# Conv attention block on one core: projection by split factors, its halves moved, one reduce per softmax fold

## The chip, the cores and the metric

The kernel runs on 1 core of one Trainium2 chip. The metric is the device time of one execution in microseconds (us), lower is better. The kernel before takes 4827.65 us, the median of three runs (4823.2 to 4829.28). The profile shows one execution of it.

## The reference, cut to what matters

Input x is (2, 256, 256, 256), as image, row, column, channel, float32. It is normalised by groups (32 groups of 8 channels over a whole image). Then comes an outlook attention with a 3 x 3 window and stride 2, 8 heads of 32 channels:

```python
pooled = mean of 2 x 2 pixels                       # 128 x 128 places, 256 channels
a = softmax((pooled @ attn_w.T + attn_b) * scale)   # per place and head: 9 x 9, over the last axis
v = for each of the 9 window positions p: x at p @ conv_w[p]        # 256 -> 256
o = a @ v                                           # per place and head: 9 x 9 times 9 x 32
y = fold(o)                                         # add the 9 results onto the 256 x 256 pixels
out = x + (y @ proj_w.T + proj_b)                   # 256 -> 256
```

Everything is float32, and so is the output.

## The kernel before, in words

**Statistics.** In the first tenth of the span VectorE takes the group statistics of both images (`image_stats`, L606), while SyncE's queue (SP) loads x. The weights are loaded and split in this time: a convolution weight w is kept as a rounded part `wvh` (type float32r) and the rest `wvl`, so that a product of float32 precision becomes three float32r products: low x high, high x low, high x high (`product`, L418).

**Steps.** Then follow 256 steps t, one for each column of 128 places (2 pixel columns) of each image; `run` (L84) writes out the first and the last and loops over the others. Each engine has its own list of work for a step, in a fixed order, and is a software pipeline: while step t combines, TensorE makes v for t+2 and the logits for t+3. A semaphore holds each piece until its inputs are there and its buffer is free. What one step does, by engine:

- TensorE (step at L495): `combine(t, 0..3)` (L457), 80 float32 products of 126 rows into two banks of `psc` in turn; `project(t-1, 0)` (L473); `transpose_slab(t+4)`; `logits(t+3)`; `v_group(t+2, 0)` and `(.., 1)` (L432; 12 and 6 products, 256 wide); `project(t-1, 1)`; `v_group(t+2, 2..4)` (6 products each, 512 wide). The five groups alternate between the two banks of `psv`, so group i waits until ScalarE's `v_out(., i-2)` has copied the bank out. A half of the projection, `project(t, h)`, is 4 float32 products 256 wide (L479); a float32 product stands in the profile as two records.
- VectorE (L725): `y_out(t, 0..3)` adds and copies the banks of `psc` into `y3` (L712, L713); `x_lo(t+3)` (L662) makes the low part of x; `res_add(t-1, 0)` (L721) adds a projected half onto the residual; `softmax_in(t+3)`: bias (L670), the maximum over 9 values by four folds (L673 to L679), subtraction (L681); `res_add(t-1, 1)`; `softmax_out(t+3)`: the sum by four folds (L687 to L693), reciprocal (L695), multiplication (L697).
- ScalarE (L584): `x_hi(t+3)` (L547), `move_v(t+1)` for half of the groups (5 transfers, L231), `pool_out(t+4)` (L577), `v_out(t+2, 0)` (two copies, L558), `exp(t+3)` (L570), `v_out(t+2, 1)` (one copy, L558), `v_out(t+2, 2..4)` (L562, L564).
- GpSimd (POOL, L382): `load_res(t)` (L362), which waits until `store_res(t-2)` has landed; `less_mean(t+4)` (L336); `sum_slab(t+5)` (L347, L349); `load_slab(t+6)` (L342), which waits for the transposes of slab t+4; then it waits for both halves of `res_add(t-1)`, runs `bias_res(t)` (L369) and issues `store_res(t-1)` (L380).
- SP (L306): `store_probs(t+2)`, which waits for the softmax; `move_v(t+1)` for the other half; `load_x(t+5)`, which waits for `x_lo(t+3)`; `load_probs(t+2)`, 14 small transfers.

The softmax has two buffers `tl`; `y3` has two, with three columns each.

## Time and profile before

| | |
|---|---|
| median of three runs | 4827.65 us |
| the profiled execution's own time | 4829.09 us |
| its span, first to last instruction | 4827.5 us |
| busy share of the span: TensorE, VectorE, GpSimd, ScalarE | 89%, 87%, 50%, 34% |
| transfers | 1180 MB, 245 GB/s on average |
| mean granted TensorE clock | 0.997 of 2.4 GHz |

Busy time of TensorE is summed over instructions that overlap, so it doesn't tell how near its peak it is; the starts of its products do. A start minus the start of the one before is the time that a product took of the stream. A note in brackets at the end of a timeline row says how long the engine stood idle before it, and what ended that.

### The profile page before, as it was taken

What the parts mean: (1) busy time and instruction counts of PE and PEld (TensorE: products, weight loads), DVE (VectorE), ACT (ScalarE), POOL (GpSimd) and SP (SyncE); (2) the same over time, 40 slices, a digit from 0 to 9 for tenths busy, and PEclk for the clock granted to TensorE, in tenths of its full rate; (3) what the DMA queues carried; (4) which work ended last, traced back from release to release, by engine and by line L of the source; (5) the groups of instructions that cost most, each with busy time, mean ns of one, the idle gap of its engine ahead of it and who ended that gap; (6) DMA issues with size and microseconds to landing.
All of it is one profiled execution on the core that took longest, in us unless ns stands there. A gap on an engine that the chain in (4) does not pass through costs nothing.

```text
span 4827.5 us, 149590 instructions
## 1 busy us (share of the span) xinstructions
PE 4295.0 (89%) x56848; PEld 3586.0 (74%) x56848; DVE 4199.2 (87%) x6996; ACT 1629.6 (34%) x3334; POOL 2392.1 (50%) x1807
## 2 busy tenths in 40 slices
PE   0001999999999999999999999999999999999998
PEld 0001788888888888888888888888888888888886
DVE  7988788888888998888898888889888888888995
ACT  0000333333333333333333333333333333333332
POOL 0001455555555555555555555555555555555553
PEclk9999999999999999999999999999999999999999
DMA  9794888888888888888888888888888888888885
GB/s 362 304 356 180 231 245 240 241 241 240 243 241 234 243 240 240 241 244 238 242 240 242 237 240 243 237 240 242 240 242 236 241 240 241 240 246 235 242 241 170
DMA packets 1000848, 1180.41 MB, mean 245 GB/s; under 512 B 416580, under 2 KB 863944, under 8 KB 995784
## 3 DMA queue, kind: packets, MB, share of 16 engines
q1 hardware_dynamic: 715400, 607.59, 42.1%
q0 software_dynamic: 110656, 402.70, 25.4%
q10 hardware_dynamic: 174080, 160.50, 14.5%
q8 instruction: 462, 7.57, 0.7%
q14 instruction: 250, 2.05, 0.1%
HBM read 627.02 MB, written 220.18 MB: 175 GB/s over the span
## 4 chain that ended last, share of the span: by engine, by line
PE 77%; DVE 13%; DMA 5%; issue 4%; ACT 1%; DVEq 0%; SPq 0%; ACTq 0%; POOL 0%
PE psv L426 30%; PE psc L468 19%; PE psp L479 16%; PE psl L452 10%; DMA agvg<-in_x 4%; DVE xl L662 3%; DVE y L713 2%; DVE res L612 2%; PE psx L488 1%; DVE slab L612 1%; DVE tl L681 1%; DVE tl L670 1%; DVE res L721 1%; DVE slab L619 1%; ACT vtok L558 0%
## 5 line engine op out<-in xcount | busy, mean ns | idle before, releaser
L426 PE MATMUL psv<-wvh,xl 128*128 128x256 f32 (+1 forms) x3072 | 1158.5, 377 | 24.8 <-ACT vtok L558 23.3
L468 PE MATMUL psc<-agvg 126*32 126x78 f32 x40960 | 1115.0, 252 | 37.0 <-issue 20.1
L468 PEld LDWEIGHTS psc<-agvg 126*32 126x32 f32 x40960 | 987.8, 112 | 193.9 <-issue 117.1
L369 POOL TENSOR_TENSOR res<-res,pb 128x1024 f32<-128x1024 f32 (+1 forms) x256 | 637.9, 2492 | 879.8 <-DVE res L721 871.1
L426 PE MATMUL psv<-wvh,xh 128*128 128x256 f32 (+1 forms) x3072 | 1037.3, 338 | 0.0
L426 PE MATMUL psv<-wvl,xh 128*128 128x256 f32 (+1 forms) x3072 | 1037.0, 338 | 0.0
L479 PE MATMUL psp<-wp,y 128*128 128x256 f32 x4096 | 995.0, 386 | 4.2 <-DVE res L721 4.0
L662 DVE TENSOR_TENSOR xl<-xraw,xh 128x1024 fp32r<-128x1024 f32 x256 | 937.2, 3661 | 4.5 <-ACT xh L547 4.5
L479 PEld LDWEIGHTS psp<-wp,y 128*128 128x128 f32 x4096 | 737.1, 189 | 130.4 <-issue 48.9
L362 POOL DMA_DIRECT2D res<-in_x x254 | 183.5, 722 | 1027.9 <-DMA out_y<-res 1004.5
L426 PEld LDWEIGHTS psv<-wvh,xl 128*128 128x128 f32 x3072 | 579.7, 189 | 147.8 <-ACT vtok L558 67.2
L577 ACT ACTIVATE pooled<-psx,pbias,pscale 128x128 f32<-128x128 f32 x512 | 206.2, 453 | 1290.3 <-PE psx L488 1001.2
L426 PEld LDWEIGHTS psv<-wvl,xh 128*128 128x128 f32 x3072 | 579.6, 189 | 79.3
L426 PEld LDWEIGHTS psv<-wvh,xh 128*128 128x128 f32 x3072 | 578.4, 188 | 68.0
L452 PE MATMUL psl<-wa,pooled 128*128 128x324 f32 x2048 | 602.8, 437 | 0.0
L712 DVE TENSOR_TENSOR y<-psc,y 128x156 f32<-128x156 f32 x1016 | 297.6, 293 | 290.2 <-PE psc L468 267.4
L558 ACT ACTIVATE vtok<-psv,vscale 128x256 f32<-128x256 f32 x768 | 331.4, 466 | 615.6 <-PE psv L426 615.6
L336 POOL TENSOR_TENSOR xraw<-xraw,gmean 128x1024 f32<-128x1024 f32 x256 | 508.6, 1987 | 32.3 <-DMA xraw<-in_x 26.9
L562 ACT ACTIVATE vtok<-psv,vscale 128x256 f32<-128x256 f32 x768 | 364.1, 474 | 434.6 <-PE psv L426 433.0
L452 PEld LDWEIGHTS psl<-wa,pooled 128*128 128x128 f32 x2048 | 370.4, 191 | 127.4 <-issue 1.2
L713 DVE COPY y<-psc 128x312 f32<-128x312 f32 (+1 forms) x1024 | 428.9, 419 | 5.4 <-PE psc L468 5.4
L689 DVE TENSOR_TENSOR quart<-half 128x144 f32<-128x144 f32 x256 | 420.6, 1643 | 8.8
(70 smaller groups left out, 4433.7 us busy)
## 6 DMA issues: line engine op xcount, KB each, us to landing
agvg<-in_x SPq DMA_DIRECT2D x32, 4096.0 KB, 12.7
slab<-in_x POOLq DMA_DIRECT2D x256, 512.0 KB, 6.7
xraw<-in_x SPq DMA_DIRECT2D x512, 256.0 KB, 5.5
res<-in_x POOLq DMA_DIRECT2D x254, 512.0 KB, 7.1
out_y<-res POOLq DMA_DIRECT2D x254, 512.0 KB
agvg<-vtok ACTq DMA_DIRECT2D x1024, 126.0 KB
agvg<-vtok SPq DMA_DIRECT2D x1024, 126.0 KB
scr_probs<-tl SPq DMA_DIRECT2D x256, 324.0 KB
```

Of the source, the lines that this page charges most:

```text
L336: nc.gpsimd.tensor_tensor(cols, cols, mean, ALU.subtract).then_inc(s_xm, 1)
L369: nc.gpsimd.tensor_tensor(tile, tile, pb[:].unsqueeze(1).unsqueeze(1).broadcast_to([P, 2, n, C]), ALU.add).then_inc(s_rb, 1)
L426: last = nc.tensor.matmul(psv[:, bank, at * C:(at + n) * C], x_part[:, k, 2 * a + row, first:first + P], w_part[:, a, ki, kj].rearrange("p ...
L452: last = nc.tensor.matmul(psl[:, n, 0:NA // 2], pooled[:, k, a], wa[:, a, n * (NA // 2):(n + 1) * (NA // 2)], start=(a == 0), stop=(a == 1))
L468: last = nc.tensor.matmul(psc[part, s % 2, n // 4, 3 * GR * (g - g0):3 * GR * (g - g0 + 1)], vg[0:KP, k, g, n * HD:(n + 1) * HD], probs[:, n],
L479: last = nc.tensor.matmul(psp[:, n], y3[:, k, a, n, 1 + h * P:1 + (h + 1) * P], wp[:, a], start=(a == 0), stop=(a == 1))
L558: nc.scalar.activation(vtok[:, k, 3 * ki + 1], psv[:, bank, n * C:(n + 1) * C], ACT.Copy, scale=vscale[:, b, ki:ki + 1]).then_inc(s_vev, 1)
L562: nc.scalar.activation(vtok[:, k, 3 * ki + 2], psv[:, bank, 0:C], ACT.Copy, scale=vscale[:, b, ki:ki + 1]).then_inc(s_vev, 1)
L662: nc.vector.tensor_tensor(halves(xl, k), by_parity(k), halves(xh, k).bitcast(F32), ALU.subtract).then_inc(s_lo, 1)
L689: nc.vector.tensor_tensor(quart[:], half[:, 0:2], half[:, 2:4], ALU.add).then_inc(s_sm, 1)
L712: nc.vector.tensor_tensor(y3[:, k, :, 0, rows], y[:, :, 0], y3[:, 1 - k, :, 2, rows], ALU.add)
L713: nc.vector.tensor_copy(y3[:, k, :, 1:3, rows], y[:, :, 1:3]).then_inc(s_ye, 1)
```

## The change

1. `project` makes its product from split factors: `yh`, `yl` and `wph`, `wpl`, 12 float32r products (`column_products`) where 4 float32 ones stood. `wph` and `wpl` are made once, on ScalarE and GpSimd. `yh` and `yl` are made in every step, by `y_hi(t)` on ScalarE and `y_lo(t)` on VectorE, 1024 elements per partition each.
2. `project(t, 0)` stands in step t behind `v_group(t+2, 2)`; `project(t, 1)` in step t+1 behind the combine. `res_add` moves with them: `res_add(t-1, 1)` behind `x_lo`, `res_add(t, 0)` at the end of the step.
3. Each set of four folds of the softmax becomes one `tensor_reduce`; there is one `tl`; `softmax_out` follows `softmax_in` directly.
4. On ScalarE `exp(t+3)` stands behind `v_out(t+2, 1)`.
5. `y3` has one buffer of three columns, of which one is carried over; `y_out` waits for `y_lo(t-1)` and no longer for the projection.

```diff
-        wp = sb("wp", [P, 2, C])
+        wph = sb("wph", [P, 2, C], F32R)
+        wpl = sb("wpl", [P, 2, C], F32R)
-        tl = sb("tl", [P, 2, NA])
-        half = sb("half", [P, 4, NF])
-        quart = sb("quart", [P, 2, NF])
+        tl = sb("tl", [P, NA])
-        y3 = sb("y3", [P, 2, 2, 3, YR])
+        y3 = sb("y3", [P, 2, 3, YR])
+        yh = sb("yh", [P, 2, 2, 2 * P], F32R)
+        yl = sb("yl", [P, 2, 2, 2 * P], F32R)
...
+        def y_columns(t):
+
+            k = ring(t, 2)
+            return y3[:, :, 0:2 + k:1 + k, 1:1 + 2 * P]
...
+            pool.wait_ge(s_wph, 1)
+            nc.gpsimd.tensor_tensor(wpl[:], wpt, wph[:].bitcast(F32), ALU.subtract).then_inc(s_wpl, 1)
+            pool.wait_ge(s_wpl, 1)
+            nc.gpsimd.memset(y3[:], 0.0).then_inc(s_zero, 1)
...
+            def column_products(n, h, into):
+
+                terms = [(y_part, w_part, a) for a in range(2)
+                         for y_part, w_part in ((yl, wph), (yh, wpl), (yh, wph))]
+                for m, (y_part, w_part, a) in enumerate(terms):
+                    last = nc.tensor.matmul(psp[:, into], y_part[:, a, 1 - n, h * P:(h + 1) * P], w_part[:, a],
+                                            start=(m == 0), stop=(m == len(terms) - 1))
+                return last
+
             def project(t, h):
-                k = ring(t, 2)
-                wait(pe, s_ye, lin(t, 4, 4))
+                wait(pe, s_yl, lin(t, 1, 1))
                 wait(pe, s_ra, lin(t, 2, h))
                 for n in range(2):
-                    for a in range(2):
-                        last = nc.tensor.matmul(psp[:, n], y3[:, k, a, n, 1 + h * P:1 + (h + 1) * P], wp[:, a],
-                                                start=(a == 0), stop=(a == 1))
+                    last = column_products(n, h, n)
                 last.then_inc(s_pj, 1)
...
-                here, ahead = present(t), present(t + 2)
+                here, ahead, behind = present(t), present(t + 2), present(t + -1)
                 if here:
                     combine(t, 0)
                     combine(t, 1)
                     combine(t, 2)
                     combine(t, 3)
-                if present(t + -1):
-                    project(t + -1, 0)
+                if behind:
+                    project(t + -1, 1)
                 if present(t + 4):
                     transpose_slab(t + 4)
                 if present(t + 3):
@@ -508,20 +530,18 @@
                 if ahead:
                     v_group(t + 2, 0)
                     v_group(t + 2, 1)
-                if present(t + -1):
-                    project(t + -1, 1)
+                    v_group(t + 2, 2)
+                if here:
+                    project(t, 0)
                 if ahead:
-                    v_group(t + 2, 2)
                     v_group(t + 2, 3)
                     v_group(t + 2, 4)
 
             run(pe, step)
-            pe.wait_ge(s_ye, 4 * NT)
+            pe.wait_ge(s_yl, NT + 1)
             pe.wait_ge(s_ra, 2 * NT)
             for h in range(2):
-                for a in range(2):
-                    last = nc.tensor.matmul(psp[:, h], y3[:, 1, a, 2, 1 + h * P:1 + (h + 1) * P], wp[:, a],
-                                            start=(a == 0), stop=(a == 1))
+                last = column_products(0, h, h)
             last.then_inc(s_pj, 1)
...
+            act.wait_ge(s_w4, 16)
+            nc.scalar.activation(wph[:], wpt, ACT.Copy).then_inc(s_wph, 1)
...
+            def y_hi(t):
+                wait(act, s_pj, lin(t, 2))
+                wait(act, s_ye, lin(t, 4, 4))
+                nc.scalar.activation(yh[:], y_columns(t), ACT.Copy).then_inc(s_yh, 1)
+
             act.wait_ge(s_ps, 3)
             act.wait_ge(s_zero, ZEROED)
 
             def step(t):
-                ahead = present(t + 2)
+                here, ahead = present(t), present(t + 2)
                 if present(t + 3):
                     x_hi(t + 3)
                 if present(t + 1):
                     move_v(act, t + 1, NG // 2, NG)
+                if here:
+                    y_hi(t)
                 if present(t + 4):
                     pool_out(t + 4)
                 if ahead:
                     v_out(t + 2, 0)
+                    v_out(t + 2, 1)
                 if present(t + 3):
                     exp(t + 3)
                 if ahead:
-                    v_out(t + 2, 1)
                     v_out(t + 2, 2)
                     v_out(t + 2, 3)
                     v_out(t + 2, 4)
 
             run(act, step)
+            act.wait_ge(s_pj, 2 * NT)
+            nc.scalar.activation(yh[:, :, 1], y3[:, :, 1, 1:1 + 2 * P], ACT.Copy).then_inc(s_yh, 1)
...
-                lg = tl[:, k].rearrange("p (q f) -> p q f", q=Q)
+                lg = tl[:].rearrange("p (q f) -> p q f", q=Q)
                 wait(dve, s_l, lin(t, 1, 1))
-                wait(dve, s_as, lin(t, 16, -16))
-                nc.vector.tensor_tensor(tl[:, k].rearrange("p (a f) -> p a f", a=2), psl[:, :, 0:NA // 2],
+                wait(dve, s_as, lin(t, 16))
+                nc.vector.tensor_tensor(tl[:].rearrange("p (a f) -> p a f", a=2), psl[:, :, 0:NA // 2],
                                         ab[:].rearrange("p (a f) -> p a f", a=2), ALU.add).then_inc(s_sm, 1)
                 dve.wait_ge(s_sm, lin(t, SM, 1))
-                nc.vector.tensor_tensor(half[:], lg[:, 0:4], lg[:, 4:8], ALU.max).then_inc(s_sm, 1)
+                nc.vector.tensor_reduce(one[:, 0], lg.rearrange("p q f -> p f q"), AX.X, ALU.max).then_inc(s_sm, 1)
                 dve.wait_ge(s_sm, lin(t, SM, 2))
-                nc.vector.tensor_tensor(quart[:], half[:, 0:2], half[:, 2:4], ALU.max).then_inc(s_sm, 1)
-                dve.wait_ge(s_sm, lin(t, SM, 3))
-                nc.vector.tensor_tensor(one[:, 0], quart[:, 0], quart[:, 1], ALU.max).then_inc(s_sm, 1)
+                nc.vector.tensor_tensor(lg, lg, over_q(one[:, 0]), ALU.subtract).then_inc(s_sm, 1)
+
+            def softmax_out(t):
+                k = ring(t, 2)
+                e = tl[:].rearrange("p (q f) -> p q f", q=Q)
+                wait(dve, s_exp, lin(t, 1, 1))
+                nc.vector.tensor_reduce(one[:, 1], e.rearrange("p q f -> p f q"), AX.X, ALU.add).then_inc(s_sm, 1)
                 dve.wait_ge(s_sm, lin(t, SM, 4))
-                nc.vector.tensor_tensor(one[:, 1], one[:, 0], lg[:, 8], ALU.max).then_inc(s_sm, 1)
+                nc.vector.reciprocal(one[:, 2], one[:, 1]).then_inc(s_sm, 1)
                 dve.wait_ge(s_sm, lin(t, SM, 5))
-                nc.vector.tensor_tensor(lg, lg, over_q(one[:, 1]), ALU.subtract).then_inc(s_sm, 1)
-
-            def softmax_out(t):
-                k = ring(t, 2)
-                e = tl[:, k].rearrange("p (q f) -> p q f", q=Q)
-                wait(dve, s_exp, lin(t, 1, 1))
-                nc.vector.tensor_tensor(half[:], e[:, 0:4], e[:, 4:8], ALU.add).then_inc(s_sm, 1)
-                dve.wait_ge(s_sm, lin(t, SM, 7))
-                nc.vector.tensor_tensor(quart[:], half[:, 0:2], half[:, 2:4], ALU.add).then_inc(s_sm, 1)
-                dve.wait_ge(s_sm, lin(t, SM, 8))
-                nc.vector.tensor_tensor(one[:, 0], quart[:, 0], quart[:, 1], ALU.add).then_inc(s_sm, 1)
-                dve.wait_ge(s_sm, lin(t, SM, 9))
-                nc.vector.tensor_tensor(one[:, 1], one[:, 0], e[:, 8], ALU.add).then_inc(s_sm, 1)
-                dve.wait_ge(s_sm, lin(t, SM, 10))
-                nc.vector.reciprocal(one[:, 2], one[:, 1]).then_inc(s_sm, 1)
-                dve.wait_ge(s_sm, lin(t, SM, 11))
                 nc.vector.tensor_tensor(e, e, over_q(one[:, 2]), ALU.mult).then_inc(s_sm, 1)
 
             def y_out(t, s):
@@ -703,14 +722,16 @@
                 y = psc[:, s % 2, :, 0:3 * n].rearrange("p a (r j) -> p a j r", j=3)
                 wait(dve, s_c, lin(t, 4, s + 1))
                 if s == 0:
-                    wait(dve, s_pj, lin(t, 2, -2))
                     wait(dve, s_ye, lin(t, 4))
-                if is_first(t):
-                    if image(t):
-                        nc.vector.tensor_copy(y3[:, k, :, 0, rows], y3[:, 1 - k, :, 2, rows])
-                else:
-                    nc.vector.tensor_tensor(y3[:, k, :, 0, rows], y[:, :, 0], y3[:, 1 - k, :, 2, rows], ALU.add)
-                nc.vector.tensor_copy(y3[:, k, :, 1:3, rows], y[:, :, 1:3]).then_inc(s_ye, 1)
+                    wait(dve, s_yl, lin(t, 1))
+
+                if not is_first(t):
+                    nc.vector.tensor_tensor(y3[:, :, 1 + k, rows], y[:, :, 0], y3[:, :, 1 + k, rows], ALU.add)
+                nc.vector.tensor_copy(y3[:, :, 0:3 - k:2 - k, rows], y[:, :, 1:3]).then_inc(s_ye, 1)
+
+            def y_lo(t):
+                wait(dve, s_yh, lin(t, 1, 1))
+                nc.vector.tensor_tensor(yl[:], y_columns(t), yh[:].bitcast(F32), ALU.subtract).then_inc(s_yl, 1)
 
             def res_add(t, h):
                 k = ring(t, 2)
@@ -732,15 +753,19 @@
                 if present(t + 3):
                     x_lo(t + 3)
                 if behind:
-                    res_add(t + -1, 0)
+                    res_add(t + -1, 1)
+                if here:
+                    y_lo(t)
                 if present(t + 3):
                     softmax_in(t + 3)
-                if behind:
-                    res_add(t + -1, 1)
-                if present(t + 3):
                     softmax_out(t + 3)
+                if here:
+                    res_add(t, 0)
 
             run(dve, step)
+            dve.wait_ge(s_yh, NT + 1)
+            nc.vector.tensor_tensor(yl[:, :, 1], y3[:, :, 1, 1:1 + 2 * P], yh[:, :, 1].bitcast(F32),
+                                    ALU.subtract).then_inc(s_yl, 1)
             dve.wait_ge(s_rb, NT + 1)
             dve.wait_ge(s_pj, 2 * NT + 1)
             nc.vector.tensor_tensor(res[:, 0, :, 0:C], psp[:], res[:, 0, :, 0:C], ALU.add).then_inc(s_ra, 1)
```

## Rows read from the trace of the kernel before

**Rows 1.** The chain that ended last, shares of the span by engine.

```profile
PE 77%; DVE 13%; DMA 5%; issue 4%; ACT 1%; DVEq 0%; SPq 0%; ACTq 0%; POOL 0%
```

**Rows 2.** Line L662: duration ns min/median/max, first and last start us.

```profile
L662 DVE TENSOR_TENSOR xl<-xraw,xh x256: 1215/3904/4891, 454.1 to 4757.3; 128x1024 fp32r<-128x1024 f32 x128
```

**Rows 3.** Timeline of TensorE, one step: start us, duration us, engine, instruction.

```profile
3008.28 4.40 PE L468 MATMUL psc<-agvg 126*32 126x78 f32 x160
...
3018.02 0.28 PE L426 MATMUL psv<-wvl,xh 128*128 128x256 f32 x1
...
3018.85 0.28 PE L426 MATMUL psv<-wvh,xh 128*128 128x256 f32 x1
...
3020.92 0.40 PE L426 MATMUL psv<-wvl,xh 128*128 128x512 f32 x1
...
3022.11 0.50 PE L426 MATMUL psv<-wvh,xl 128*128 128x512 f32 x1
3022.45 0.40 PE L426 MATMUL psv<-wvl,xh 128*128 128x512 f32 x1
...
3024.77 0.40 PE L426 MATMUL psv<-wvh,xh 128*128 128x512 f32 x1
```

**Rows 4.** Timeline of ScalarE and its queue, the same step.

```profile
3009.12 1.21 ACT L547 ACTIVATE xh<-xraw 128x1024 fp32r<-128x1024 f32 x1
3009.26 5.25 ACTq L231 DMA_DIRECT2D agvg<-vtok  x5
3014.87 0.81 ACT L577 ACTIVATE pooled<-psx,pbias,pscale 128x128 f32<-128x128 f32 x2 [4.54 <-PE psx L488]
3018.46 0.84 ACT L558 ACTIVATE vtok<-psv,vscale 128x256 f32<-128x256 f32 x2 [2.78 <-PE psv L426]
3020.94 0.75 ACT L570 ACTIVATE tl<-tl 128x648 f32<-128x648 f32 x1 [1.65 <-DVE tl L681]
3021.60 0.46 ACT L558 ACTIVATE vtok<-psv,vscale 128x256 f32<-128x256 f32 x1
```

**Rows 5.** Who waited for whom: us in total, times, longest us.

```profile
PEld psv L426 <- ACT vtok L558: 67.2, 116, 5.6
...
PE psv L426 <- ACT vtok L558: 23.3, 36, 5.1
```

**Rows 6.** Timeline of VectorE, the same step.

```profile
3009.74 0.32 DVE L712 TENSOR_TENSOR y<-psc,y 128x156 f32<-128x156 f32 x1
...
3013.22 4.11 DVE L662 TENSOR_TENSOR xl<-xraw,xh 128x1024 fp32r<-128x1024 f32 x1
...
3017.85 0.82 DVE L670 TENSOR_TENSOR tl<-psl,ab 128x648 f32<-128x648 f32 x1
...
3020.08 0.83 DVE L681 TENSOR_TENSOR tl<-tl,one 128x648 f32<-128x648 f32 x1
...
3021.72 2.66 DVE L687 TENSOR_TENSOR half<-tl 128x288 f32<-128x288 f32 x1
...
3025.29 0.60 DVE L695 RECIPROCAL one<-one 128x72 f32<-128x72 f32 x1
3025.93 0.83 DVE L697 TENSOR_TENSOR tl<-tl,one 128x648 f32<-128x648 f32 x1
```

**Rows 7.** Timeline of GpSimd, the same step; idle before in brackets.

```profile
3012.29 0.72 POOL L362 DMA_DIRECT2D res<-in_x  x1 [4.08 <-DMA out_y<-res]
...
3014.96 1.27 POOL L347 TENSOR_TENSOR slab<-slab 128x512 f32<-128x512 f32 x1
...
3021.67 2.39 POOL L369 TENSOR_TENSOR res<-res,pb 128x1024 f32<-128x1024 f32 x1 [3.07 <-DVE res L721]
```

**Rows 8.** Timeline of VectorE and GpSimd in another step.

```profile
3861.10 0.72 POOL L362 DMA_DIRECT2D res<-in_x  x1 [4.74 <-DMA out_y<-res]
...
3861.33 4.80 DVE L662 TENSOR_TENSOR xl<-xraw,xh 128x1024 fp32r<-128x1024 f32 x1
```

**Rows 9.** Transfers by issuing line: count, KB each, us to landing.

```profile
slab<-in_x POOLq DMA_DIRECT2D x256, 512.0 KB, 6.7
```

More of the change, by code:

```diff
@@ L9 @@
 ACT = mybir.ActivationFunctionType
+AX = mybir.AxisListType
 B, H, W, C = 2, 256, 256, 256
@@ L28 @@
 AD = 16 * (GT + 1)
-SM = 12
+SM = 6
 SCR = 128 * 664
@@ L32 @@
 KJ_AT = (1, 2, 0)
-W_DMAS = 6
+W_DMAS = 5
 ZEROED = 7
@@ L142, in build @@
             "p (a i j c) -> p a i j c", a=2, i=3, j=3)
-        avgm = half[:].rearrange("p q f -> p (q f)")[:, 0:P]
+        avgm = one[:].rearrange("p q f -> p (q f)")[:, 0:P]
+        wpt = vtok[:, 2, 5:7].rearrange("p q c -> p (q c)").rearrange("p (a c) -> p a c", a=2)
         slabf = slab[:].rearrange("p k e f -> p (k e f)")
@@ L152, in build @@
         NS = B * (C + 1)
-        tlf = tl[:].rearrange("p k f -> p (k f)")
-        mean_c, rstd_c = (tlf[:, n * NS:(n + 1) * NS].rearrange("p (b c) -> p b c", b=B) for n in range(2))
+        vtf = vtok[:, 2].rearrange("p q c -> p (q c)")
+        mean_c, rstd_c = (vtf[:, n * NS:(n + 1) * NS].rearrange("p (b c) -> p b c", b=B) for n in range(2))
         psv = ps("psv", [P, 2, 512])
@@ L168, in build @@
         s_wl = sem("s_conv_weights_lo")
+        s_w4 = sem("s_proj_weights")
+        s_wph = sem("s_proj_weights_hi")
+        s_wpl = sem("s_proj_weights_lo")
         s_zero = sem("s_zeroed")
@@ L197, in build @@
         s_ye = sem("s_y_evacuated")
+        s_yh = sem("s_y_hi")
+        s_yl = sem("s_y_lo")
         s_pj = sem("s_projected")
@@ L274, in store_probs @@
                 dst = bass.AP(scr.tensor, ring(t, 3) * SCR + NA, [[NA, P], [1, NA]])
-                sp.dma_start(dst, tl[:, k]).then_inc(s_as, 16)
+                sp.dma_start(dst, tl[:]).then_inc(s_as, 16)
             def load_probs(t):
@@ L319, in _ @@
         def _(pool):
-            nc.gpsimd.memset(tlf[:, 0:2 * NS], 0.0).then_inc(s_zero, 1)
-            nc.gpsimd.memset(y3[:], 0.0).then_inc(s_zero, 1)
+            nc.gpsimd.memset(vtf[:, 0:2 * NS], 0.0).then_inc(s_zero, 1)
             nc.gpsimd.memset(vzero[:], 0.0).then_inc(s_zero, 1)
@@ L568, in exp @@
                 k = ring(t, 2)
-                wait(act, s_sm, lin(t, SM, 6))
-                nc.scalar.activation(tl[:, k], tl[:, k], ACT.Exp, scale=SCALE).then_inc(s_exp, 1)
+                wait(act, s_sm, lin(t, SM, 3))
+                nc.scalar.activation(tl[:], tl[:], ACT.Exp, scale=SCALE).then_inc(s_exp, 1)
             def pool_out(t):
@@ L691, in softmax_out @@
-                nc.vector.tensor_tensor(one[:, 0], quart[:, 0], quart[:, 1], ALU.add).then_inc(s_sm, 1)
-                dve.wait_ge(s_sm, lin(t, SM, 9))
-                nc.vector.tensor_tensor(one[:, 1], one[:, 0], e[:, 8], ALU.add).then_inc(s_sm, 1)
-                dve.wait_ge(s_sm, lin(t, SM, 10))
+                nc.vector.tensor_reduce(one[:, 1], e.rearrange("p q f -> p f q"), AX.X, ALU.add).then_inc(s_sm, 1)
+                dve.wait_ge(s_sm, lin(t, SM, 4))
                 nc.vector.reciprocal(one[:, 2], one[:, 1]).then_inc(s_sm, 1)
-                dve.wait_ge(s_sm, lin(t, SM, 11))
+                dve.wait_ge(s_sm, lin(t, SM, 5))
```

4 lines of the change are left out of this document (1 added, 3 removed).

## The prediction, made before the changed kernel was run

> **What bounds the kernel.** The chain of waits gives TensorE 77% of the span and no other engine more than 13% [rows 1]. One step (one output column pair, 256 of them) takes 16.88 us on average: 255 steps lie between the first and the last start of the same VectorE instruction [rows 2]. TensorE's timeline of one step, which begins at 3008.28, shows products back to back: a 256-wide one of split factors every 0.118 us (seven intervals from 3018.02 to 3018.85), a 512-wide one every 0.232 us (ten from 3022.45 to 3024.77). From 3018.85 to the second 512-wide product at 3020.92 lie one of the first kind, one of the second and the eight records of half a projection: 2.07 - 0.35 = 1.72 us, 0.215 us a record [rows 3]. So I cost by TensorE's stream, and ask of every other engine only whether it is late for it. All times "at x" below are us after a step's first combine product.
>
> **The change part by part.**
>
> (a) Projection. Eight records of 0.215 us become twelve 256-wide products of split factors, the kind of v_group 0: 1.72 - 1.42 = 0.30 us less, 512 times: **-156 us**. Bounds: nothing gained if the pitch of `psv` doesn't hold here (0); I take the pitch, as shapes and types are the same. The three last half products add and save under 1 us.
>
> (b) v_group 2 now follows v_group 1 at once. It writes the bank that `v_out(t+2, 0)` empties with two ScalarE copies. In the rows these run from 3018.46 to 3019.30, while group 1's last product starts at 3018.85 [rows 3, 4]: the next could start at 3018.97 and must wait to about 3019.35. Until now half a projection stood there and covered it; that cover is gone. Wait 0.38 us, and after such a wait the second product comes 0.34 us behind the first (3022.11, 3022.45) instead of 0.23 [rows 3]: 0.48 us a step, **+123 us**. Bounds 0.3 to 0.6 us (77 to 154).
>
> (c) `exp` moves behind `v_out(t+2, 1)`, so group 3 no longer waits for a copy queued behind it. The waits put 67.2 us in 116 waits on the weight loads and 23.3 us on the products [rows 5]; the stream loses the latter and about 0.1 us of restart per wait: **-35 us**, between 23 and 67.
>
> (d) VectorE. The four max folds lie between 3017.85+0.85 and 3020.08 (1.38 us), the four sum folds between 3021.72 and 3025.29 (3.57 us, 2.2 of them in which the first fold is held by POOL) [rows 6, 7]. Each set becomes one reduce over the same 648 elements. No row has a reduce; the nearest is the add L670 over 648, 0.82 us. Bounds: that row, and twice it (1.64), if the stride of 72 elements between the 9 values of an output halves the rate; I take 0.82, 0.85 with the semaphore, since the work per element is the same. Added is `y_lo`, of `x_lo`'s shape: 1.22 us alone, 4.89 at worst [rows 2]. VectorE isn't the bound, so all this counts only in the next two points. The Trainium skill (Advanced Engine Details and Errata, SBUF Cachelines) speaks against the fold: it wants two accesses in a 16-byte line, else there is a penalty, and here every access is in another line. By that the sum would be the third rival's; no row here shows it.
>
> (e) Group 4 now waits for `v_out(t+2, 2)`, behind `exp`, behind the softmax, behind `y_lo`. Walk it. ScalarE's transfer issues end at about 6.3 and `pool_out` starts at 6.6 [rows 4]; `y_hi` (1.2 us, as L547) comes first, done at 7.8 or later, and pushes `pool_out` to 8.6, well ahead of `v_out` at 9.9. POOL: the transposes were seen at 6.6 [rows 4], now 0.3 sooner; `load_slab` waits for them, takes about 0.6 us of register work (my estimate; at least 0) and 0.72 of issue, to 7.6; `bias_res` follows directly. Two-input VectorE work and POOL exclude each other: L662 in rows 6 lasts until 1.10 us after L347 ends [rows 7], and at 3861.33 it loses although only a POOL transfer issue (3861.10) was under way [rows 8]. So `bias_res` runs 7.65 to 10.05 (2.39 [rows 7]) and `y_lo` ends at 11.15. Project(t, 0) needs it at 12.1: hidden. Add 0.85, reduce 0.85, subtract to `exp` 0.86, `exp` to copy 0.66, two copies 0.84 [rows 4, 6]: bank free at 15.2. Group 4 would start at 10.57 - 0.30 + 0.12 + 0.48 + 1.39 + 1.42 + 1.39 = 15.07. So 0 to 0.25 us a step; I take 0.1: **+26 us**. If `res` lands late, `y_lo` gets ahead of `bias_res` and there is no wait.
>
> (f) Hidden: the split of the projection's weights on ScalarE and POOL (under the statistics, whose VectorE work both wait for), the dropped wait of `y_out`, and the single `tl` (probabilities are stored at the step's start, needed free at 11). SP: `store_probs` follows a softmax that ends some 1.5 us sooner, so `move_v`, `load_x` and `load_probs` behind it start sooner; no cost. The tail: `res_add(t, 0)` comes a step earlier, one split pair more: within 3 us.
>
> Sum: -156 + 123 - 35 + 26 = -42 us on the profiled execution's 4829.1 (span 4827.5; the median of the runs, 4827.65, is 1.4 lower): 4787, **I say 4786 us**, 16.7 us a step.
>
> **The rivals.**
>
> 1. *Slower: the last multiply of the softmax behind POOL's next step.* `exp` at 13.7, reduce at 14.45, reciprocal at 15.3, multiply (L697, two SBUF inputs) at 15.95 [rows 6]. POOL's store now goes out at 10.0, not 15.8. If it lands as fast as now (POOL sat 4.08 us after a 0.73 us issue [rows 7]), `load_res` is issued at 14.8 and holds POOL to the end of L347, 3.94 us later [rows 7]: the multiply ends at 19.4, `res_add` at 20.0, and `y_out(t+1, 0)`, due at 1.46 of the next step (18.2; [rows 6], 3009.74), is 1.9 us late; the combine runs out of banks. Price about 2 us a step in which it happens. Point: `load_res` before 16.0, that is a store in under 5.3 us. For it: 4.8 is the row. Against: the store now follows the slab's load by 3 us on the same queue instead of 6, amid the probabilities' small transfers; a load issued in that stretch takes 6.7 us [rows 9], which puts `load_res` at 17.3. It decides from 21 steps of 256 on. In half the steps: 4787 + 256 = 5043; in a fifth: 4889. Chance 0.24.
>
> 2. *Little: the locks fall badly, group 4 waits 0.25 us, and (b) is at its upper end.* 4787 + 38 + 31 = 4856; half of that 4820. Transfers crowd a shorter step too. Chance 0.13 within 10 us of no change, 0.04 beyond.
>
> 3. *Slower: the strided reduce at half rate.* 1.64 instead of 0.82 us moves group 4's bank by 0.8 us: 4787 + 0.8 x 256 = 4992; the multiply moves to 17.6, into POOL's path, for up to 5100. The page of the Trainium skill named in (d) would have it so. Chance 0.09.
>
> 4. *Faster: `y_lo` always first and the wait in (b) at its lower end.* 4787 - 26 - 46 = 4715; half of it, 4750, is likelier. Contained in the forecast's case.
>
> 5. *The change isn't what it says*: the products of split factors aren't at the 0.118 pitch with `wph` as moving operand. Then -156 falls to 0: 4943. Against: same types, same widths as L426. Chance 0.02 (with the slower ones).
>
> **How the numbers follow.** About 0.2% (10 us) is what a measurement here can tell from no change. Forecast's case, 4740 to 4818: 0.48. Within 10 us: 0.13. Slower: 0.24 + 0.09 + 0.04 + 0.02 = 0.39. As cases of both signs hold much, the forecast's own range is 4740 to 4818; the range that leaves out 2 in 10 goes on upward into rivals 1 and 3, to 5000.
>
> **What would show it.** Right: L479's successor at 0.118 us a product; a wait of TensorE for `v_out(.,0)` of about 0.4 us in nearly every step; none for the copy at group 3; some for the one behind `exp` at group 4; `y_lo` at 2 to 3.5 us in most steps; `x_lo` mostly near 1.2; reduces at 0.82; POOL's `load_res` starting after the multiply. Wrong: the multiply at 3 to 4 us and TensorE waiting in the combine for `y_out` (rival 1); reduces at 1.6 (rival 3); a step above 16.9 us.

## The result, and the profile after

The changed kernel takes 5074.91 us (median of 4 runs, 5050.2 to 5100.08), the kernel before 4826.26 us (median of 4 runs, 4823.2 to 4829.28): ratio 1.0512, 95% interval 1.0477 to 1.0548. It is 249 us slower. The forecast of 4786 us was on the wrong side, and the range, which ended at 5000, did not hold it. The profiled execution took 5050.2 us, with a span of 5048.6; it is the shortest of the four. Where the runs of one kernel lie more than 1.5% apart (e4 and e5 below), only the shortest of them is compared with other kernels.

The chain that ended last, as shares of the span by engine, is the counterpart of [rows 1]:

```profile
PE 29%; DVE 22%; issue 20%; ACTq 13%; ACT 12%; DMA 4%; DVEq 1%; SPq 0%; POOL 0%
```

TensorE had 77% of it and has 29%: the chain now goes through the softmax, the copies and the queues ("issue" is time in which an engine waited for nothing that the profile shows; ACTq and the like are an engine's queue of transfers). The two reduces and the multiply behind them, with `x_lo` and `y_lo`, by line (duration in ns, least, median and most, then first and last start in us; [rows 2] is the first one's counterpart):

```profile
L693 DVE TENSOR_TENSOR xl<-xraw,xh x256: 1212/1216/3722, 447.2 to 4975.3; 128x1024 fp32r<-128x1024 f32 x128
L704 DVE TENSOR_REDUCE one<-tl x256: 1320/1429/1479, 451.5 to 4981.4; 128x72 f32<-128x648 f32 x128
L712 DVE TENSOR_REDUCE one<-tl x256: 1337/1371/1471, 454.7 to 4984.5; 128x72 f32<-128x648 f32 x128
L716 DVE TENSOR_TENSOR tl<-tl,one x256: 832/834/4540, 456.7 to 4986.6; 128x648 f32<-128x648 f32 x128
L734 DVE TENSOR_TENSOR yl<-y,yh x256: 1206/3274/3931, 487.9 to 5022.4; 128x1024 fp32r<-128x1024 f32 x128
```

A step is now (4975.3 - 447.2) / 255 = 17.76 us, where it was 16.88. The reduces take 1.43 and 1.37 us where I had written 0.82, and the multiply, never over 0.84 before, goes up to 4.54. The groups by line (busy us, mean ns of one, idle time of the engine before them) give the totals:

```profile
L734 DVE TENSOR_TENSOR yl<-y,yh 128x1024 fp32r<-128x1024 f32 x256 | 749.0, 2926 | 207.3 <-ACT yh L606 206.9
L716 DVE TENSOR_TENSOR tl<-tl,one 128x648 f32<-128x648 f32 x256 | 372.8, 1456 | 8.8
```

The multiply loses 372.8 - 256 x 0.834 = 159 us to something: 52 of the 256 take over 1 us. Who waits for whom, the counterpart of [rows 5] (us in total, times, longest):

```profile
POOL res L378 <- DMA out_y<-res: 1586.4, 249, 8.6
...
PE psc L484 <- DVE y L730: 121.0, 51, 3.0
...
PE psv L442 <- ACT vtok L586: 102.1, 190, 1.6
PE psv L442 <- ACT vtok L580: 60.4, 256, 3.1
```

TensorE has three waits that it lacked or hardly had: for the copies of `v_out(.,0)` (L580, at group 2, all steps), for the copies of `v_out(.,2)` behind `exp` (L586, at group 4, 190 steps), and in the combine for `y_out` (L730, 51 steps). The timeline of an ordinary step, whose first combine product is at 2288.44, the counterpart of [rows 3, 4, 6] (start us, duration us; in brackets the idle time before it):

```profile
2298.31 1.21 ACT L580 ACTIVATE vtok<-psv,vscale 128x256 f32<-128x256 f32 x3 [1.19 <-PE psv L442]
...
2298.70 0.28 PE L442 MATMUL psv<-wvh,xh 128*128 128x256 f32 x1
...
2299.20 0.50 PE L442 MATMUL psv<-wvh,xl 128*128 128x512 f32 x1 [0.23 <-ACT vtok L580]
...
2299.54 0.39 PE L442 MATMUL psv<-wvl,xh 128*128 128x512 f32 x1
...
2300.51 1.43 DVE L704 TENSOR_REDUCE one<-tl 128x72 f32<-128x648 f32 x1
...
2300.70 0.28 PE L494 MATMUL psp<-wph,yl 128*128 128x256 f32 x1
...
2302.00 0.28 PE L494 MATMUL psp<-wph,yh 128*128 128x256 f32 x1
...
2302.84 0.75 ACT L592 ACTIVATE tl<-tl 128x648 f32<-128x648 f32 x1 [3.32 <-DVE tl L706]
...
2303.28 0.40 PE L442 MATMUL psv<-wvh,xh 128*128 128x512 f32 x1
2303.49 0.46 ACT L584 ACTIVATE vtok<-psv,vscale 128x256 f32<-128x256 f32 x1
...
2303.85 0.46 ACT L586 ACTIVATE vtok<-psv,vscale 128x256 f32<-128x256 f32 x1
...
2304.36 0.50 PE L442 MATMUL psv<-wvh,xl 128*128 128x512 f32 x1 [0.69 <-ACT vtok L586]
...
2304.70 0.39 PE L442 MATMUL psv<-wvl,xh 128*128 128x512 f32 x1
```

The projection runs at (2302.00 - 2300.70) / 11 = 0.118 us a product, as forecast. At group 2 the gaps are 0.50 and 0.34 us where 0.118 and 0.232 would do: 0.49 us lost. At group 4, 1.08 and 0.34 where 0.46 together would do: 0.96 us lost in this step. The copies that group 4 waits for start 0.65 us or more behind `exp`, and `exp` behind a reduce of 1.43. And one of the 51 steps in which the combine waits:

```profile
686.71 0.72 POOL L378 DMA_DIRECT2D res<-in_x  x1 [6.07 <-DMA out_y<-res]
...
686.97 4.39 DVE L716 TENSOR_TENSOR tl<-tl,one 128x648 f32<-128x648 f32 x1
687.28 2.57 PE L484 MATMUL psc<-agvg 126*32 126x78 f32 x96
...
690.74 1.21 POOL L365 TENSOR_TENSOR slab<-slab 128x256 f32<-128x256 f32 x1
691.28 0.68 DVE L742 TENSOR_TENSOR res<-psp,res 128x512 f32<-128x512 f32 x1
...
691.89 0.30 DVE L729 TENSOR_TENSOR y<-psc,y 128x156 f32<-128x156 f32 x1
...
692.63 2.18 PE L484 MATMUL psc<-agvg 126*32 126x78 f32 x60 [2.79 <-DVE y L730]
...
694.87 0.58 PE L494 MATMUL psp<-wph,yl 128*128 128x256 f32 x1
...
695.68 0.28 PE L494 MATMUL psp<-wph,yl 128*128 128x256 f32 x1
```

POOL issues `load_res` 0.26 us before the multiply starts; the multiply then lasts 4.39 us, until POOL is nearly through its own run of work; `res_add` and `y_out` come behind it, and TensorE stands 2.79 us with both banks full. That is the mechanism of the first rival.

How often this happens hangs on the order of the two. I set each of the 256 multiplies against the nearest issue of `load_res`. 59 start within 3.5 us behind one, and 52 of these are held; of the other 197 none is. In the median step the multiply starts 17.0 us after the step's first combine product and the issue 0.6 us behind it. But the issue varies: in 30 of 253 steps it comes before 17.0, in 4 before 15.95, where the forecast had the multiply. The 52 held multiplies form 21 rows of neighbouring steps. In 17 of the 21 the first of the row meets an issue that came at 16.1 to 16.9; a held multiply makes the next step's late (20.4 in the median), so that this one is caught too.

The clock granted to TensorE adds a little. Stretches of the same place (us in the stretch, busy time of each engine, granted clock, DMA share):

```profile
678.00:686.00 8.00, 7.27 (x45) 6.09 (x44) 7.12 (x5) 3.04 (x8) 2.63 (x2) 1.00 0.81 244
...
692.60:696.50 3.90, 3.87 (x74) 3.65 (x75) 2.63 (x7) 0.00 (x0) 0.00 (x0) 0.61 0.84 222
```

Behind the idle 2.79 us the granted clock is 0.61 for 3.9 us, a mean that holds both its levels, 1.2 and 2.4 GHz. Before the stall 96 records of the combine take 2.57 us, 0.027 each. Behind it the last 64 and three products of the projection take 695.68 - 692.63 = 3.05 us, where 64 x 0.027 + 3 x 0.118 = 2.08 would do: about 1 us more, an estimate from these rows. Over the span the granted clock is 0.986, and was 0.997 before; 1.1% of 5048.6 us is 56 us, an upper bound, as TensorE stands idle for part of the time.

**Where 249 us come from.** From the starts of TensorE's products I took the length of each block of 251 steps, before and after. A step went from 16.91 to 17.82 us: the projection gives back 0.62 (2 x 0.31) and group 3's wait 0.15; group 2's wait costs 0.49, group 4's 0.60, the combine 0.47 in the mean (its median is not longer: it is the collisions), which leaves about 0.1, nearly all of it in the projection's block right behind the combine, where the rows above show the lower clock. 0.91 x 255 = 232 us on a profiled run that is 221 us longer than the profiled one of before; 7 of the 11 us between are a loop that begins earlier (447.2 us, and 454.1 before, [rows 2]).

### The profile page after: what moved, and what is told of

Its sections match the earlier page's. It is cut to its first block, busy times and chain, and to the rows that moved or that the text cites. A ratio compares the mean times of both kernels' runs of the same rounds, so it can differ in the third digit from the quotient of the medians.

```text
span 5048.6 us, 151734 instructions
## 1 busy us (share of the span) xinstructions
PE 4263.6 (84%) x58900; PEld 3588.9 (71%) x58900; DVE 4082.4 (81%) x5713; ACT 1831.5 (36%) x3592; POOL 2280.4 (45%) x1808
## 4 chain that ended last, share of the span: by engine, by line
PE 29%; DVE 22%; issue 20%; ACTq 13%; ACT 12%; DMA 4%; DVEq 1%; SPq 0%; POOL 0%
ACTq L239 12%; PE psv L442 12%; PE psc L484 7%; PE psp L494 6%; DVE one L704 6%; ACT yh L606 4%; DMA agvg<-in_x 4%; DVE tl L706 3%; DVE tl L701 3%; DVE yl L734 3%; PE psl L468 3%; ACT xh L569 2%; ACT vtok L586 2%; DVE res L643 2%; DVE one L712 1%
## 5 line engine op out<-in xcount | busy, mean ns | idle before, releaser
L442 PE MATMUL psv<-wvh,xl 128*128 128x256 f32 (+1 forms) x3072 | 1145.7, 373 | 162.8 <-ACT vtok L586 102.1
L734 DVE TENSOR_TENSOR yl<-y,yh 128x1024 fp32r<-128x1024 f32 x256 | 749.0, 2926 | 207.3 <-ACT yh L606 206.9
L606 ACT ACTIVATE yh<-y 128x1024 fp32r<-128x1024 f32 x256 | 271.5, 1061 | 1347.5 <-PE psp L494 1072.1
L494 PE MATMUL psp<-wph,yl 128*128 128x256 f32 x2052 | 616.5, 300 | 11.5 <-DVE yl L734 9.1
L358 POOL DMA_DIRECT2D slab<-in_x x256 | 185.5, 725 | 942.9 <-PE psx L510 535.9
L494 PE MATMUL psp<-wpl,yh 128*128 128x256 f32 x2052 | 585.4, 285 | 1.4 <-issue 1.4
L494 PE MATMUL psp<-wph,yh 128*128 128x256 f32 x2052 | 584.5, 285 | 0.0
L712 DVE TENSOR_REDUCE one<-tl 128x72 f32<-128x648 f32 x256 | 353.2, 1380 | 208.8 <-ACT tl L592 208.8
L584 ACT ACTIVATE vtok<-psv,vscale 128x256 f32<-128x256 f32 x768 | 360.6, 470 | 317.0 <-PE psv L442 316.6
```

Of the source, the lines that this page charges most:

```text
L442: last = nc.tensor.matmul(psv[:, bank, at * C:(at + n) * C], x_part[:, k, 2 * a + row, first:first + P], w_part[:, a, ki, kj].rearrange("p ...
L494: last = nc.tensor.matmul(psp[:, into], y_part[:, a, 1 - n, h * P:(h + 1) * P], w_part[:, a], start=(m == 0), stop=(m == len(terms) - 1))
L584: nc.scalar.activation(vtok[:, k, 3 * ki + 2], psv[:, bank, 0:C], ACT.Copy, scale=vscale[:, b, ki:ki + 1]).then_inc(s_vev, 1)
L606: nc.scalar.activation(yh[:], y_columns(t), ACT.Copy).then_inc(s_yh, 1)
L712: nc.vector.tensor_reduce(one[:, 1], e.rearrange("p q f -> p f q"), AX.X, ALU.add).then_inc(s_sm, 1)
L734: nc.vector.tensor_tensor(yl[:], y_columns(t), yh[:].bitcast(F32), ALU.subtract).then_inc(s_yl, 1)
```

## The experiments

The two theories at issue. **A**: the reduces. Their stride makes them 1.4 us; this delays `exp`, so the copy that group 4 waits for, and it delays the multiply into POOL's path. **B**: the new order itself (waits at group 2 and 4, the early store) costs this whatever the reduces take.

Each edit is shown against the changed kernel (e9's too), cut to the lines that matter; semaphore updates, waits and counts that go with them are left out.

**e1, reduces over neighbours.** It leaves out the right sums: each fold takes nine neighbouring elements.

```diff
-nc.vector.tensor_reduce(one[:, 0], lg.rearrange("p q f -> p f q"), AX.X, ALU.max)
+nc.vector.tensor_reduce(one[:, 0], tl[:].rearrange("p (f q) -> p f q", q=Q), AX.X, ALU.max)
```

(and the same for the sum.)

> Both reduces read 9 neighbouring elements instead of 9 that lie 72 apart; each then folds the wrong nine, so maxima and sums are not the softmax's, and all instructions, waits and sizes stay. Theory (the stride halves the reduce's rate, 1.38 to 1.43 us instead of 0.82, and moves the bank of v_group 4): reduces at 0.82 to 0.85 us, the wait of v_group 4 falls from about 0.6 us a step to 0 to 0.25, the multiply comes 1.1 us earlier and collides with POOL in under 10% of the steps instead of 22%: 4790 to 4880 us. Rival (a reduce costs 1.4 us whatever it reads, or the time went elsewhere): reduces stay near 1.4, 5050 to 5100 us.

4805.43 us (ratio 0.995, 0.9934 to 0.9967), 269 less than the changed kernel. Both reduces, by line:

```profile
L704 DVE TENSOR_REDUCE one<-tl x256: 827/828/829, 452.2 to 4743.5; 128x72 f32<-128x648 f32 x128
L712 DVE TENSOR_REDUCE one<-tl x256: 827/828/830, 455.0 to 4746.1; 128x72 f32<-128x648 f32 x128
```

Nothing but the order in which two instructions read differs, and more than the whole loss is gone. The step is 16.88 us. The multiply starts at 15.93 after the step's first combine product, `load_res` at 17.97, and three multiplies are held instead of 52, though the issue of `load_res` varies as much as before (in 30 steps it comes before 17.0). So the stride is the cause of the whole loss; what the new order costs against the old one is measured in e8 and e10.

**e2, how near must the neighbours be.** Stride of 2 elements (8 bytes) in the max, 4 (16 bytes) in the sum; the folds again take other elements.

```diff
-nc.vector.tensor_reduce(one[:, 1], e.rearrange("p q f -> p f q"), AX.X, ALU.add)
+nc.vector.tensor_reduce(one[:, 1].rearrange("p (a b) -> p a b", b=4),
+                        tl[:].rearrange("p (a q b) -> p a b q", q=Q, b=4), AX.X, ALU.add)
```

> The maximum reads elements 2 apart (8 bytes), the sum elements 4 apart (16 bytes); again the wrong nine are folded. If two elements in each 16 bytes are enough for full rate, the maximum takes 0.82 us and the sum 1.4. If any stride costs, both take 1.4. If only long strides cost, both take 0.82.

One run, 4802.73 us. Both lines:

```profile
L704 DVE TENSOR_REDUCE one<-tl x256: 827/828/832, 452.9 to 4734.7; 128x72 f32<-128x648 f32 x128
L712 DVE TENSOR_REDUCE one<-tl x256: 1315/1326/1352, 455.4 to 4737.2; 128x72 f32<-128x648 f32 x128
```

8 bytes apart the reduce is at full rate, 16 bytes apart it isn't: 1.33 us, nearly what 288 bytes cost. The time lies among e1's (4798.17 to 4812.27) although the sum is slow: the multiply then starts at 16.4, and six are held. As far as one run tells, a slow sum by itself costs nothing here. The Trainium skill (Advanced Engine Details and Errata, SBUF Cachelines) asks for two accesses in a 16-byte line; these rows agree.

**e3, POOL held back.** Changed kernel, and POOL's step starts only when the last softmax is through.

```diff
 def step(t):
+    if present(t + 2):
+        wait(pool, s_sm, lin(t, SM, 3 * SM))
     if present(t):
         load_res(t)
```

> POOL begins step t (load_res, less_mean, sum_slab) only once softmax_out(t+2), the last multiply of step t-1, is done. Theory (in 22% of the steps the multiply stands behind POOL and the combine waits 2 to 3 us for y_out): multiply at 0.83 us in every step, TensorE's combine block back from 4.86 to 4.4 us on average, step 17.3: about 4930 us, 4910 to 4970. Rival (slow steps come from late transfers or the clock, and the multiply only stands beside them): 5040 to 5100.

4884.65 us (1.0124, 1.0105 to 1.0143): 190 less. The multiply is free of POOL in all steps:

```profile
L718 DVE TENSOR_TENSOR tl<-tl,one x256: 832/833/836, 457.8 to 4814.4; 128x648 f32<-128x648 f32 x128
```

So the collision is worth 190 of the 249 us with the slow reduces in place, 3.7 us for each of the 51 steps. I had expected 105 to 165. The two profiled runs are 172 us apart (the changed kernel's is its shortest), and TensorE's blocks account for them: the mean combine went from 4.86 to 4.36 us (128 us in all), the projection's block behind it from 1.63 to 1.53 (26), group 3's block with the wait of group 4 from 1.91 to 1.85 (16). The mean of `y_lo` fell from 2.93 to 2.36 us and the granted clock is back at 0.996.

**e4, four folds in place of each reduce**, in the new order.

```diff
-nc.vector.tensor_reduce(one[:, 0], lg.rearrange("p q f -> p f q"), AX.X, ALU.max)
+nc.vector.tensor_tensor(half[:], lg[:, 0:4], lg[:, 4:8], ALU.max)
+nc.vector.tensor_tensor(quart[:], half[:, 0:2], half[:, 2:4], ALU.max)
+nc.vector.tensor_tensor(one[:, 0], quart[:, 0], quart[:, 1], ALU.max)
+nc.vector.tensor_tensor(one[:, 1], one[:, 0], lg[:, 8], ALU.max)
```

(and the same for the sum.)

> The changed kernel with the four folds of before in place of each reduce, one tl. Theory (strided reduce 1.41 us equals four free folds, 1.38 us, so the reduce buys only freedom from POOL's lock): 5040 to 5130 us, same or slightly slower, with the sum folds now sometimes behind POOL. Rival (the reduce is what made the kernel slower than before): under 4950.

Median 5155.97 us; the runs lie between 5014.53 and 5185.46, on both sides of what I expected, so no interval is given. Whether the folds are a little better or worse than the strided reduces isn't decided by this. They are no way back to e1's 4805 us: a set of four takes as long as the strided reduce (1.38 us, [rows 6]), and in the profiled run, one of the long ones (5172.62), 56 multiplies are held, with a mean of 1.56 us over all.

**e5, `exp` behind the copies of `v_out(t+2, 2)`**, which takes away group 4's wait.

```diff
     v_out(t + 2, 0)
     v_out(t + 2, 1)
+    v_out(t + 2, 2)
 if present(t + 3):
     exp(t + 3)
 if ahead:
-    v_out(t + 2, 2)
     v_out(t + 2, 3)
```

> On ScalarE exp(t+3) stands behind v_out(t+2, 2) instead of in front of it; nothing else changes. Theory (v_group 4's 0.6 us wait is the copy queued behind exp, that behind the longer softmax): that wait falls to about 0, TensorE's last block from 3.49 to 2.9 us; VectorE's multiply and the res_add behind it still end at 18.4, so y_out of the next step is 0.3 to 0.5 us late, and the collisions with POOL stay: 4900 to 5000 us. Rival (the wait at group 4 has another cause): last block unchanged, 5040 to 5100.

A miss, and the most useful one: 5152.02 us at the least, 77 above the changed kernel's median and 52 above its longest run (the median is 5270.15, the longest run 5309.45; no interval). Group 4's wait is gone (groups 3 and 4 take 2.87 us, not 3.49), and the kernel is slower. The multiply, and what TensorE waits for, in the profiled run, which is the longest:

```profile
L716 DVE TENSOR_TENSOR tl<-tl,one x256: 832/3138/4524, 459.2 to 5246.6; 128x648 f32<-128x648 f32 x128
```

```profile
PE psc L484 <- DVE y L730: 427.1, 163, 4.5
```

TensorE waits in 163 steps instead of 51, and 147 multiplies are held instead of 52. In the median step of the changed kernel `load_res` is issued 0.6 us behind the start of the multiply, here 0.3 us ahead of it. TensorE's stream got shorter by 0.6 us, and the softmax didn't. I read it so that group 4's wait had been what kept POOL behind the multiply; e6 was made to test that.

**e6, e5 and e3 together**: both edits as shown there.

> e5's edit and e3's together (POOL begins its step after the last multiply). Theory: neither collisions nor the wait at group 4; what is left of the strided reduces is VectorE's lateness for y_out: 4780 to 4850 us. If the two causes were one and the same, it would be no better than e3, 4885.

4769.98 us (0.9874, 0.9858 to 0.9891), below the range given, though the reduces are as slow as ever:

```profile
L714 DVE TENSOR_REDUCE one<-tl 128x72 f32<-128x648 f32 x256 | 363.8, 1421 | 280.8 <-ACT tl L594 280.8
```

With POOL in its way, removing group 4's wait cost 77 us or more; with POOL held back it gains 115 (4884.65 to 4769.98). This pair shows that the slow reduce does most of its harm by two roads: the bank of group 4, and POOL. What is left to the slow reduces is the 36 us between this and e11, which differs from it in the pairs and their buffer alone.

**e7, a projection half behind group 1**, as before, to cover group 2's wait.

```diff
     v_group(t + 2, 1)
-    v_group(t + 2, 2)
 if here:
     project(t, 0)
 if ahead:
+    v_group(t + 2, 2)
     v_group(t + 2, 3)
```

> project(t, 0) stands behind v_group(t+2, 1) again, so it covers the wait for the bank of group 2. Theory A (group 4 starts when its bank is free, set by the softmax and not by TensorE's own work, so TensorE's 0.49 us wait at group 2 costs nothing in this kernel): group 2's wait vanishes, project waits about 1 us for y_lo, and the time stays, 5030 to 5110 us. Theory B (the waits add up as my sum had them): minus 0.49 us a step, plus whatever y_lo is late.

5005.93 us (1.0388, 1.0337 to 1.0438): 69 less, 24 under A's range. Group 2's wait is gone, but TensorE now waits 92.4 us in 114 steps for `y_lo` (L734), which has less time, and 48 multiplies are still held. Group 2's wait was real and isn't the cause of the loss.

**e8, the whole computation with a fast reduce.** The columns of the logits are put in pairs (36 x 9 x 2 instead of 9 x 72), by reordering `attn_wt` and `attn_b` where they are prepared; each reduce then reads elements 8 bytes apart, and the last multiply writes the old order into a buffer of its own, which the store reads in place of `tl`.

```diff
+pr = sb("pr", [P, NA])
...
-nc.vector.tensor_reduce(one[:, 0], lg.rearrange("p q f -> p f q"), AX.X, ALU.max)
+nc.vector.tensor_reduce(one[:, 0].rearrange("p (o i) -> p o i", i=2),
+                        lg.rearrange("p o q i -> p o i q"), AX.X, ALU.max)
...
-nc.vector.tensor_tensor(e, e, over_q(one[:, 2]), ALU.mult)
+nc.vector.tensor_tensor(pr[:].rearrange("p (q o i) -> p q o i", q=Q, i=2),
+                        e.rearrange("p o q i -> p q o i"), rec, ALU.mult)
...
+attn_wt = attn_wt.reshape(C, Q, NF // 2, 2).transpose(0, 2, 1, 3).reshape(C, NA)
```

(`rec` stands for the reciprocals, broadcast over `q`.)

> The full computation with the logits' columns in pairs (36 x 9 x 2), so that each reduce reads elements 8 bytes apart, and the last multiply writes them back into the old order into a buffer of its own. Theory (line rule of 16 bytes, as e2 showed it): reduces 0.83 us, the reordering multiply also 0.83, time as e1, 4790 to 4830 us. If the reordering multiply pays for its pattern (1.4 us) it is 4830 to 4880.

4790.91 us (0.9919, 0.9903 to 0.9936), as expected. My forecast had been 4786. Reduce and multiply:

```profile
L705 DVE TENSOR_REDUCE one<-tl x256: 827/828/832, 452.1 to 4725.7; 128x72 f32<-128x648 f32 x128
```

```profile
L718 DVE TENSOR_TENSOR pr<-tl,one x256: 832/834/4523, 456.1 to 4729.7; 128x648 f32<-128x648 f32 x128
```

The multiply reorders at no cost. `load_res` is now issued 2.2 us behind the start of the multiply in the median step, and four multiplies are held. Group 4 still loses about 0.2 us a step, and group 2 its 0.49.

**e9, the split products without the other changes**: projection halves, `res_add` and folds at the places of the kernel before; `y_hi` behind `v_out(t+2, 2)` and `y_lo` at the end of VectorE's step. Three things stay as in the changed kernel: one `tl`, one `y3`, and `exp` behind `v_out(t+2, 1)`. The folds are e4's; of TensorE's step:

```diff
 if behind:
-    project(t + -1, 1)
+    project(t + -1, 0)
...
     v_group(t + 2, 1)
-    v_group(t + 2, 2)
-if here:
-    project(t, 0)
+if behind:
+    project(t + -1, 1)
 if ahead:
+    v_group(t + 2, 2)
```

> The split-factor projection alone: both halves where they stood before (behind the combine and behind v_group 1, one step late), four folds, y_hi behind v_out(t+2, 2), y_lo at the end of VectorE's step; one tl and one y3 as in the changed kernel. Theory (TensorE's products cost 0.31 us less a half, but y_lo adds 1.2 us or more to a VectorE step that was already 14.9 of 16.9 us with its waits for POOL): TensorE's two project blocks 1.52 and 1.42 us, no wait at group 2, y_out late: 4780 to 4930 us. Rival (TensorE stays the bound): 4670 to 4720.

4884.46 us (1.0124, 1.0107 to 1.0141), slower than before, though a half takes 0.31 us less. What TensorE waits for, and the group that shows why:

```profile
PE psc L486 <- DVE y L745: 276.1, 251, 4.1
```

```profile
L723 DVE TENSOR_TENSOR quart<-half 128x144 f32<-128x144 f32 x256 | 502.9, 1964 | 8.8
...
L749 DVE TENSOR_TENSOR yl<-y,yh 128x1024 fp32r<-128x1024 f32 x256 | 313.9, 1226 | 3.1 <-ACT yh L608 3.1
```

`y_lo` adds 1.23 us to VectorE in a step, a small fold stands under POOL for a mean of 1.96 (1.64 before), and `y_out` is late for the combine in nearly all steps (251). With the folds VectorE has no room for the split, at least with `y_lo` at this place; so some change to the folds was needed.

**e10, e9 with e8's reduces** (its edit in place of e4's): the old order, split products, pairs.

> e9's places of the halves, with e8's reduces over pairs in place of the folds (no lock, 0.83 us each). VectorE's step falls by about 2.5 us against e9: TensorE the bound, 4680 to 4780 us. If the locks of x_lo, y_lo and the multiplies with POOL decide, above 4800.

4651.32 us (0.9643, 0.9627 to 0.9659), 29 better than expected, and the fastest of all. TensorE's largest waits within the steps, and the multiply:

```profile
PEld psc L485 <- issue: 138.4, 317, 3.0
PEld psc L485 <- DVE y L734: 76.0, 240, 1.7
```

```profile
L719 DVE TENSOR_TENSOR pr<-tl,one x256: 832/1500/3070, 457.4 to 4586.4; 128x648 f32<-128x648 f32 x128
```

Only 3 of its products wait for a copy. Before, both kinds of wait were there too (117.1 and 71.2 us on the weight loads). The step is 16.25 us, 0.66 less than before, and the projection's blocks, with the first product behind each, are 0.63 shorter. The multiply takes over 1 us in 253 of 256 steps (before, in none), and the kernel is the fastest all the same: it starts at 14.55 in the median step, 2.9 us earlier than before.

**e11, e8 with e6's two edits** (pairs in the new order, `exp` behind the copies, POOL behind the softmax).

> The changed kernel with e8's pairs, exp behind v_out(t+2, 2) and POOL behind the softmax (e6). Only the wait of group 2 (0.49 us) and 0.1 to 0.2 us of mixed waits are left: step 16.6, 4740 to 4770 us. If e6 already had all there was, 4770.

4734.02 us (0.9809, 0.9793 to 0.9825), 6 below the range given. The new order at its best is still 83 us behind the old one, of which group 2's 0.49 x 255 = 125 is more than all.

**e12, e11 with e7's edit**, to win that back.

> e11 with project(t, 0) behind v_group(t+2, 1), as in e7. Here group 4 doesn't bind, so the 0.49 us of group 2 should show in full where e7 gave 0.34, less what y_lo (ends at 8.5 to 11) is late for a start at 10.1: step 16.05 to 16.4, 4620 to 4710 us. If y_lo stands behind bias_res in most steps, 4740 and more.

A miss: 4734.75 us (0.9814, 0.9786 to 0.9842), nothing gained. Half the steps do take 16.04 us or less, but the mean is 16.56 (16.58 in e11):

```profile
PE psp L497 <- DVE yl L739: 89.6, 73, 4.5
```

In 73 steps the half comes before its `y_lo`, which has to get past `x_lo` and `bias_res`. In this order a half in that place reads columns that were combined in the same step; in e10 it reads those of the step before.

## Why the prediction was wrong

The step that failed is the price of the reduce in (d): "I take 0.82". It measured 1.43 and 1.37 us, so 0.6 and 0.55 more than a contiguous read (e1). I had chosen L670 as the nearest row "since the work per element is the same"; but L670 reads neighbours, and the reduce reads every 72nd element, which was the very thing in doubt. The page of the Trainium skill that I named against it was right. The reduces lie between my two bounds, 0.82 and 1.64, and nearer the upper, which the forecast gave and didn't follow. The third rival, to which I gave 0.09, was this mechanism with a price of 1.64 and 4992 to 5100 us; 5074.91 lies in it, in part by luck, as said below.

Point by point:

- (a), -156 us: 0.118 us a product and 0.31 us a half, -158. Right.
- (b), 0.48 us a step: 0.49. Right.
- (c), -35 us: group 3 has no wait left, 0.15 us a step, -38. Right.
- (d), that all of it is hidden: wrong by the size of one term. 0.6 us in the max reduce went on into (e), and both together put the multiply at 17.03 us after the step's first product, where I had 15.95.
- (e), 0.1 us a step: 0.60. The mechanism was right (the copy behind `exp`), as were, within 0.2 us, `bias_res` at 7.65 to 10.05 and the store at 10.0 (7.83 to 10.21 and 10.16 in the step above); what was off is the 0.6 us of the reduce that it inherited. With the fast reduce (e8) it is 0.2, inside my 0 to 0.25.
- The first rival, which I had held off by `load_res` at 17.3 against a multiply from 15.95 to 16.8: POOL's first instruction of `load_res` did come at 17.4 in the median step; the issue follows 0.54 us of register work later, at about 17.9, which the forecast had left out. The multiply came 1.1 us late, at 17.03, and most of the margin was gone. That the issue varies from step to step, the forecast left out as well: 30 steps have it before 17.0, 4 before 15.95. So the first rival ran as a consequence of the third: 51 steps with a wait of TensorE, and 190 us by e3, 3.7 a step where the rival had about 2, since a collision carries over to the next step.
- The third rival's sum added 0.8 us for each step at group 4, 205 us, and left at most 108 for the collision ("up to 5100"). Measured were 0.5 us a step more than I had taken there, 127 us, and 190 for the collision. Its mechanism was right and its chance too small; that its total fits is in part luck, since its two terms err in opposite ways.

With the price right, the rest of the sum stood: e8, which computes the same and differs only in the layout that makes the reduce fast (and in the buffer for it), came at 4790.91 against the 4786 forecast. Some luck is in the last 5 us: with group 4 at 0.2 us a step instead of 0.1 the terms as measured add up to -158 + 125 - 38 + 51 = -20, thus 4809 from the profiled 4829.1, and what made up for that I haven't taken apart.

The whole loss can be laid out in measured steps: from before to e10 (split products and fast reduces at the old places) -176 us; from e10 to e8 (the new places of the halves, of `res_add`, `y_hi` and `y_lo`) +140; from e8 to the changed kernel (fast reduces to strided ones) +284. They sum to +248. So the split products are worth having once the reduces are fast (with the folds, e9, they cost 57 us), the new places cost in themselves, through group 2's bank and what is left at group 4, and the stride of the reduces destroys both.

Not tried: the strided reduces at the old places, a slow maximum with a fast sum, and fast reduces without the split products, so that the 176 us aren't divided between the two. Left open: why the issue of `load_res` varies as it does, and how far a store that lands earlier or later would move the number of collisions.

## What to carry to other kernels

Before one instruction replaces several, look at the distance between the elements that it reads one after the other: here the layout decided between 0.83 and 1.43 us, and a distance of 8 bytes, which cost no time to arrange, was enough. When the price of a new instruction is unknown, bound it by a row with the same access pattern and not by one with the same element count, and follow the upper bound through every wait that inherits it: 0.6 us in each of two reduces, 256 times, became 284 us. When two engines get in each other's way by the order of their starts, look at how far that order varies, and not at its median alone. And a wait on the bottleneck engine may be what keeps two other engines apart; take it away (e5) only with the order of those two made firm by a wait of its own (e6).
